# Two weight sums and the first hidden tile's statistics change places in a fused perceiver kernel

### What is the reference?

```python
def ternarize_weights(w):
    gamma = jnp.mean(jnp.abs(w))
    return jnp.sign(jnp.round(w / (gamma + EPS))) * gamma

def bitlinear(x, w):
    xn = layer_norm(x)
    x_hat = xn + stop_gradient(absmax_quant(xn) - xn)
    w_hat = w + stop_gradient(ternarize_weights(w) - w)
    return jnp.einsum('bsd,od->bso', x_hat, w_hat)

h = bitlinear(x, w_fc)              # 512 -> 2048
h = jax.nn.gelu(h, approximate=False)
return bitlinear(h, w_proj)         # 2048 -> 512
```

### What was edited?

On ScalarE a one-column Gelu and the sums of weight quarters 0 and 1 now stand between token tiles 0 and 1; before, they stood among the Gelu blocks of tile 0 (the one-column Gelu is new). Quarters 2 and 3 and the first two Gelu blocks of tile 1 move as well. On VectorE the statistics and the mean of hidden tile 0 now come right after the last token clip, and behind them the low half of token tile 2, the mean of the weights and the scales of tiles 2 and 3.

```diff
--- before.py
+++ after.py
@@ -1256,17 +1256,19 @@
 
             every = range(NFB)
             high_tile("T2", 0, xt_high)
+            act.activation(small[:, 35:36], minus_magic, ACT.Gelu)
+            abs_sum(0)
+            abs_sum(1)
             high_tile("T2", 1, xt_high)
-            gelu(0, (0,))
-            abs_sum(0)
-            gelu(0, (1, 2))
-            abs_sum(1)
+            gelu(0, (0, 1, 2))
+            abs_sum(2)
             gelu(0, (3,))
+            abs_sum(3)
+            gelu(1, (0,))
             high_tile("T2", 2, xt_high)
-            abs_sum(2)
-            abs_sum(3)
+            gelu(1, (1,))
             centre_hidden(0)
-            gelu(1, every)
+            gelu(1, (2, 3))
             high_tile("T2", 3, xt_high)
             signs(0, pj_rounded[0], pj_signed, PJT)
             signs(1, pj_rounded[1], pj_signed, PJT)
@@ -1652,8 +1654,6 @@
             tokens0(2)
             out1(3)
             tokens0(3)
-            low_tile("T2", 2, xt_high, 2 * T + 3)
-            up_scaled(2, 4)
 
             def hidden_stats(t):
                 for n in range(NFB):
@@ -1678,8 +1678,6 @@
 
             def hidden_clipped(t):
                 u = 8 * (t % 2)
-                if t == 0:
-                    mean_abs(("wp",), 8, F0 * D)
                 dve.wait_ge(h_centred, t + 1)
                 gm = hsc[:, u + 4:u + 8]
                 link(dve.tensor_reduce(gm[:, 0:1], hb[:, t % 2, :], AX_X, ALU.max, apply_absolute_value=True))
@@ -1713,6 +1711,9 @@
 
             hidden_stats(0)
             hidden_means(0)
+            low_tile("T2", 2, xt_high, 2 * T + 3)
+            mean_abs(("wp",), 8, F0 * D)
+            up_scaled(2, 4)
             hidden_clipped(0)
             low_tile("T2", 3, xt_high, 2 * T + 4)
             hidden_stats(1)
```

### What does the profiler show before the change?

One profiled execution on the slowest core, in us unless ns is written; L12 is line 12 of the kernel. 1 busy time (PEld: TensorE's weight loads), 2 busy tenths in 40 slices (PEclk: granted clock), 3 DMA queues, 4 the chain that ended last, 5 costly groups with the idle time before them and its releaser, 6 DMA issues.

```text
span 569.4 us, 7788 instructions
## 1 busy us (share of the span) xinstructions
PE 540.6 (95%) x2922; PEld 432.5 (76%) x2922; DVE 361.5 (63%) x732; ACT 273.2 (48%) x507; POOL 153.5 (27%) x178
## 2 busy tenths in 40 slices
PE   5999999999799999999999989989999999999997
PEld 2665666867688877789889868779987877777785
DVE  4588379968879995555475379878766343454400
ACT  4975303368757345553363464534245544563200
POOL 5140200220738014211111115300022433596000
PEclk9999899999999999999999999999999999999999
DMA  8440142170060130600420020301005341110001
GB/s 349 193 148 1 45 177 105 44 295 2 0 251 38 32 126 1 249 1 2 157 94 1 1 92 1 139 2 52 1 1 184 135 151 57 57 46 1 2 37 38
DMA packets 7381, 47.09 MB, mean 83 GB/s; under 512 B 816, under 2 KB 1072, under 8 KB 4272
## 3 DMA queue, kind: packets, MB, share of 16 engines
q1 hardware_dynamic: 7344, 46.59, 21.7%
HBM read 45.54 MB, written 1.05 MB: 82 GB/s over the span
## 4 chain that ended last, share of the span: by engine, by line
PE 60%; DVE 27%; ACT 7%; issue 4%; DMA 1%; SPq 0%; POOL 0%; DVEq 0%; ACTq 0%
PE bank L470 12%; PE bank L472 10%; PE bank L471 10%; PE bank L559 3%; PE bank L684 2%; DVE STG L1900 2%; PE bank L809 2%; PE bank L1022 2%; PE bank L1021 2%; PE bank L1020 2%; PE bank L772 2%; PE bank L733 2%; DVE CONST L1583 2%; DMA STG<-in_wq 1%; PE bank L481 1%
## 5 line engine op out<-in xcount | busy, mean ns | idle before, releaser
L2023 POOL TENSOR_SCALAR PW<-PW,CONST 128x256 f32<-128x256 f32 x64 | 30.0, 482 | 119.5 <-DVE CONST L1800 109.5
L1962 POOL TENSOR_TENSOR RING<-STG,RING 128x512 fp32r<-128x512 f32 (+1 forms) x27 | 31.7, 1200 | 78.2 <-DVE NX L1477 39.8
L1900 DVE TENSOR_TENSOR STG<-STG,bank 128x512 f32<-128x512 f32 x33 | 22.5, 682 | 33.1 <-ACT STG L1387 33.0
L1424 DVE TENSOR_TENSOR PTW<-bank,PTW 128x512 fp32r<-128x512 f32 x32 | 22.1, 690 | 32.8 <-ACT PTW L1091 32.8
L470 PE MATMUL bank<-XT,RING 128*128 128x512 f32 (+1 forms) x104 | 38.3, 368 | 2.3 <-DVE STG L1900 1.4
L1319 ACT ACTIVATE PW<-bank,CONST 128x256 f32<-128x256 f32 x32 | 15.2, 475 | 51.4 <-DVE CONST L1787 51.4
L1991 POOL TENSOR_SCALAR STG<-STG,CONST 128x512 f32<-128x512 f32 x24 | 19.6, 839 | 75.1 <-DVE CONST L1591 75.1
L471 PE MATMUL bank<-XT,RING 128*128 128x512 f32 (+1 forms) x104 | 37.2, 357 | 0.0
L472 PE MATMUL bank<-XT,RING 128*128 128x512 f32 (+1 forms) x104 | 37.1, 357 | 0.0
L684 PE MATMUL bank<-FCT,XT 128*128 128x512 f32 x128 | 31.5, 397 | 0.7 <-ACT HB L1225 0.5
L712 PE MATMUL bank<-PJT,HT 128*128 128x512 f32 x128 | 30.4, 394 | 0.3 <-issue 0.3
(11 more groups left out here) (311 smaller groups left out, 1601.3 us busy)
## 6 DMA issues: line engine op xcount, KB each, us to landing
STG<-in_queries SPq DMA_DIRECT2D x4, 2176.0 KB, 8.4
STG<-in_mlp SPq DMA_DIRECT2D x11, 704.0 KB, 4.2
STG<-in_values SPq DMA_DIRECT2D x4, 1280.0 KB, 6.3
STG<-in_fc SPq DMA_DIRECT2D x4, 1024.0 KB, 5.9
STG<-in_pj SPq DMA_DIRECT2D x4, 1024.0 KB, 4.9
STG<-in_fold_qk SPq DMA_DIRECT2D x1, 2048.0 KB, 12.1
STG<-in_fold_vo SPq DMA_DIRECT2D x1, 2048.0 KB, 7.4
WDF<-in_wd SPq DMA_DIRECT2D x2, 1024.0 KB, 7.6
```

What stands on the lines that cost most here:

```text
L1424: dve.tensor_tensor(dst, psum(x)[:, :] if src is None else src, high.bitcast(F32), ALU.subtract).then_inc(*freed(x))
L1900: dve.tensor_tensor(hh[k % 2], sg[k % 2], bank[bank_of[x] + 1][:, :], ALU.mult).then_inc(*freed(x))
L1962: last = pool.tensor_tensor(dst[:, s], raw[:, s], high[:, s].bitcast(F32), ALU.subtract)
L2023: last = pool.tensor_scalar(pw[:, b % 4, i, :], pw[:, b % 4, i, :], mxs[:, u + 4 + i:u + 5 + i], 1.0, ALU.mult, ALU.mult)
```

### How fast was the old version?

| | before |
|---|---|
| median of three runs | 569.3 us |
| profiled execution, its own time | 571.33 us |
| its span in the profile | 569.4 us |
| TensorE matmul busy | 540.6 us (95%) |
| VectorE busy | 361.5 us (63%) |
| ScalarE busy | 273.2 us (48%) |
| GpSimd busy | 153.5 us (27%) |
| low half of token tile 2 on VectorE, its start and time | 139.10, 0.69 us, after 0.23 us of waiting for ScalarE |
| last token clip on VectorE, its start and time | 138.32, 0.55 us |
| clip of hidden tile 0 on VectorE, its start and time | 149.99, 1.82 us |
| sum of the projection weights on TensorE, its start | 142.91, after 0.81 us of waiting for ScalarE |

### Faster or slower?

Run time went up by 0.77%.

The changed kernel takes 574.11 us (median of four runs, 573.09 to 575.47) against 569.23 us, a ratio of 1.0077 with a 95% interval of 1.0058 to 1.0097. It is slower by 4.9 us, where 1.2 us faster was forecast. The profiled execution took 574.45 us, its span is 572.4 us.

A forecast was written before the change was run, and what follows sets the result against it. VectorE's order of work and its hand-over with ScalarE set the pace; 1.7 us off the path, less about 0.3 us for token tile 1 and 0.2 us for handshakes, nets about 1.2 us: 568.1 us, range 566.4 to 569.7.

The forecast's parts named there:

- the price of the scales: On VectorE, low half of token tile 2, the mean (0.7 us) and the scales were to take about 2.6 us.
- should hold nobody: GpSimd's rounding and the signs were to come about 2 us sooner and delay no engine.
- VectorE's 1.50 us wait: VectorE's wait before the clip of hidden tile 0, as centring on ScalarE began only at 145.31; predicted to go.
- ScalarE's rest: A 5.31 us rest on ScalarE, to take 1.28 us of table load and two sums of about 2.0 us from 124.9.
- the forecast charged 0.3 us: Pulled ScalarE work was to end near 130.5, about 0.3 us after token tile 1 is ready, with VectorE waiting for it.
- TensorE's wait for the total: TensorE's 0.81 us wait, predicted to go because the sums end earlier, but behind the same clip.
- the forecast 1.2: Net gain of about 1.2 us at hidden tile 0's clip, done near 150.6 instead of 151.81.
- the 0.2 us taken off for handshakes: An allowance of 0.2 us for handshakes, set against the 1.7 us taken off the path.
- such a shift would carry to the end: TensorE and VectorE stay busy behind hidden tile 0's clip, so the gain of about 1.2 us should reach the kernel's end.
- The slower way named beforehand: Second pulled sum finds weights not landed, token tile 1 cast 2 to 3 us late, later tiles slip; near 570.5 us.

### Why was the prediction wrong?

**The main cause: the scales ran beside GpSimd's rounding.** The change makes the mean of the projection weights ahead of the scales of tiles 2 and 3, and the mean starts the rounding. Eleven VectorE operations on two columns then took 0.57 to 0.64 us in place of 0.16 or 0.17, together 5.11 us more, on the path to the clip of hidden tile 0. With the rounding held back behind the scales, and all else of the change kept, they fell back to 0.16 to 0.18 us, hidden tile 0's transposes began 26.15 us after those of token tile 0 in place of 31.33 (28.26 before the change), and the kernel fell from 574.11 to 570.59 us. Rounding in pieces of 256 or 1024 columns made them 0.42 or 1.06 us, and they end within 0.03 us of the rounding instruction beside them, so each waits until the GpSimd instruction in flight has ended. The Trainium skill, "SBUF — State Buffer", section "SBUF: two separate sides", says that VectorE and GpSimd share a pair of ports as an exclusive lock, held for a whole instruction, which VectorE operations need that are in a two-port mode or have two SBUF inputs (the latter only against a GpSimd instruction that reads SBUF). The trace agrees: 0.42, 0.63 and 1.06 us go with the length of the piece.

**The step that failed** is the price of the scales: "about 2.6 us", taken from a trace in which GpSimd stood idle beside them; measured from their first operation to the maximum they took 7.7 us (141.15 to 148.88). With it fell the sentence that the earlier rounding "should hold nobody". The trace before the change held a sign of this: its clip of hidden tile 0 ran beside the rounding and took 1.82 us, while the clips of the other three hidden tiles, with no rounding beside them, took 1.35 to 1.40, and one rounding instruction beside that clip took 1.65 us in place of 0.69:

```profile
149.99 1.82 DVE L1630 TENSOR_SCALAR HB<-HB,CONST 128x2048 f32<-128x2048 f32 x1
...
165.86 1.35 DVE L1630 TENSOR_SCALAR HB<-HB,CONST 128x2048 f32<-128x2048 f32 x1
```

```profile
150.71 1.65 POOL L1991 TENSOR_SCALAR STG<-STG,CONST 128x512 f32<-128x512 f32 x1
```

**A cost that the sum did not have: TensorE's clock.** Its wait ahead of hidden tile 0 grew from 1.81 to 6.76 us; behind it the granted clock was 0.50, which is 1.2 GHz, and the stretch from the transposes to the down projection grew from 4.10 to 6.18 us. With 26 matmuls put into the changed kernel's wait it was 4.10 us again and the kernel took 572.52 us, 1.6 us less. The Trainium skill, "TensorE: Matmul & The Clock Gate", section "What's actually happening", says that an idle array is dropped to 1.2 GHz; the trace agrees with its 0.50.

**What was right in the sum but not enough.** VectorE's 1.50 us wait did go, the sums did fit ScalarE's rest (token tile 1 was cast 0.04 us after it was ready; the forecast charged 0.3 us, by a slip, as its own terms, 124.9 plus 1.28 plus twice 2.0, end at 130.2 and not at 130.5), and TensorE's wait for the total went. With the rounding held back and so the scales at full speed, the transposes of hidden tile 0 began 2.1 us sooner than before, more than the forecast 1.2: the slip of 0.3 us, the 0.2 us taken off for handshakes and a clip of 1.46 in place of 1.82 us come to about the difference. The claim that such a shift would carry to the end could not show in the changed kernel, which had none, and held only in part where the shift was there. With the rounding held back, ScalarE stood for GpSimd in front of the signs of quarter 1, the down projection waited 2.02 us, and 570.59 us came out. With those signs put behind the hidden tile's high halves the kernel took 568.43 us, 0.8 us under before, as 0.95 us of the 2.05 us gained at the transposes reached the block's end. So rounding early slows the scales, and rounding late holds the signs.

**The slower way named beforehand** (the second sum's weights not landed, about 570.5 us) did not occur; that sum ran at 126.31 without a wait.

The ScalarE part alone took 571.66 us, although hidden tile 0's transposes came no later: TensorE's small waits had merged into one of 3.66 us, with the clock at 0.52 behind it. That accounts for 0.85 us in the block by the trace; the rest of its 2.45 us is not settled, and the trace has a further 1.6 us far behind the block.

### What carries over to other kernels?

Before moving work on one engine, ask what its result releases on the others and what will then run side by side: a duration read where GpSimd was idle does not hold beside GpSimd, and here a chain of eleven small VectorE operations paid one GpSimd instruction for each. Such chains belong outside GpSimd's work, or GpSimd's pieces should be short (256 in place of 512 columns gave back 2.3 us). Work done early may merely join TensorE's rests into one, and a long rest can be paid again in clock: behind rests of 3.66 and 6.76 us the granted clock was 0.52 and 0.50 here.

### What did the runs show of the hardware that was not expected?

A VectorE operation on two columns per partition waited for the GpSimd instruction beside it to end: 0.42, 0.63 and 1.06 us for 256, 512 and 1024 columns, against 0.16 us alone. The kind of operation matters. Beside the rounding, two-column operations of all three kinds were slow, and so were one-column ones with two inputs from SBUF, as in the run with the signs behind the hidden tile, where GpSimd rounded until 157.34:

```profile
155.57 0.15 DVE L1447 TENSOR_SCALAR CONST<-CONST 128x1 int32<-128x1 int32 x1
...
156.04 0.63 DVE L1450 SCALAR_TENSOR_TENSOR CONST<-CONST 128x1 f32<-128x1 f32 x1
156.71 0.64 DVE L1449 SCALAR_TENSOR_TENSOR CONST<-CONST 128x1 f32<-128x1 f32 x1
157.38 0.16 DVE L1450 SCALAR_TENSOR_TENSOR CONST<-CONST 128x1 f32<-128x1 f32 x1
```

A one-column operation with one tensor (0.15 us here), the maximum over 2048 columns (2.27 us beside the rounding, 2.29 us without, for the next hidden tile) and the statistics (2.46 us for four, with and without) kept their times. The wait goes the other way too: beside the clip over 2048 columns one rounding instruction took 1.65 us before the change and 1.66 us with the rounding held back, in place of 0.69.
